# Identity products in TensorE's waits, context loaded first, rows' places signalled early, and block ends without a drain of GpSimd

**Trace summary.** How to read it: one execution, slowest core, us unless ns; L and a number is a source line. 1 busy time by engine, 2 the same in 40 slices (tenths; PEclk the granted TensorE clock), 3 DMA queues, 4 the chain that set the end, 5 groups by cost and what they waited for, 6 DMA issues and landing times. The chain is left out here.

```text
span 1757.1 us, 32995 instructions
## 1 busy us (share of the span) xinstructions
PE 1460.4 (83%) x11834; PEld 1103.5 (63%) x11834; DVE 948.9 (54%) x1942; ACT 720.2 (41%) x1585; POOL 557.7 (32%) x905
## 2 busy tenths in 40 slices
PE   4898769893789876999558999998759999999876
PEld 3565446582567534999335666665458787778755
DVE  2576455154865642222556677677336666666652
ACT  1465445331456631221126666666534333333211
POOL 2110016304655403000511346651016554445310
PEclk8799989997899988999669999999869999999876
DMA  5332085544766248996465545544040000000001
GB/s 143 79 87 51 2 322 222 201 139 161 200 151 144 62 161 318 338 344 252 154 155 136 131 102 123 122 111 111 2 140 14 19 32 32 32 31 25 2 7 48
DMA packets 95674, 215.39 MB, mean 123 GB/s; under 512 B 14528, under 2 KB 65088, under 8 KB 85920
## 3 DMA queue, kind: packets, MB, share of 16 engines
q1 hardware_dynamic: 80288, 184.51, 36.0%
q10 hardware_dynamic: 10624, 16.26, 2.5%
q0 software_dynamic: 4608, 12.59, 2.2%
HBM read 147.91 MB, written 65.40 MB: 121 GB/s over the span
## 5 line engine op out<-in xcount | busy, mean ns | idle before, releaser
L1066 DVE TENSOR_REDUCE a_sb_mx<-a_mx 128x4 f32<-128x1024 f32 x192 | 234.8, 1223 | 117.8 <-PE a_mx L886 115.2
L807 ACT ACTIVATE a_sb_probs<-a_ex 128x512 f32<-128x512 f32 x368 | 200.3, 599 | 149.4 <-PE a_ex L909 149.1
L1464 DVE RECIPROCAL a_sb_rden<-a_ot 128x256 f32<-128x256 f32 x64 | 111.1, 1737 | 44.2 <-PE a_ot L1341 44.2
L268 POOL DMA_INDIRECT a_sb_landing<-f_y_slots,g_pos x48 | 47.9, 997 | 264.1 <-POOLq L145 250.6
L909 PE MATMUL a_ex<-a_sb_QP,a_sb_KP 49*128 49x256 f32 x736 | 94.4, 333 | 29.2 <-ACT a_sb_probs L807 21.5
L922 PE MATMUL a_ot<-a_sb_probs,a_sb_v 128*32 128x256 f32 x1536 | 112.2, 413 | 7.5 <-ACT a_sb_probs L807 7.5
L886 PE MATMUL a_mx<-a_sb_KP,a_sb_QP 48*128 48x256 f32 x768 | 89.7, 311 | 31.7 <-DVE a_sb_mx L1066 21.2
L909 PEld LDWEIGHTS a_ex<-a_sb_QP,a_sb_KP 49*128 49x128 f32 x736 | 58.4, 191 | 81.2 <-issue 54.2
L1273 ACT ACTIVATE a_sb_whole<-a_gp 128x512 f32<-128x512 f32 x64 | 38.2, 597 | 170.5 <-PE a_gp L1293 170.5
L886 PEld LDWEIGHTS a_mx<-a_sb_KP,a_sb_QP 48*128 48x128 f32 x768 | 63.1, 198 | 43.8 <-DVE a_sb_mx L1066 25.8
L1449 DVE TENSOR_REDUCE a_sb_mx<-a_sc 128x2 f32<-128x256 f32 (+1 forms) x128 | 62.1, 547 | 43.4 <-PE a_sc L1310 43.1
(11 more groups left out here) (442 smaller groups left out, 3557.8 us busy)
## 6 DMA issues: line engine op xcount, KB each, us to landing
f_sb_wb<-f_w SPq DMA_DIRECT2D x20, 2052.0 KB, 10.7
a_q_moved<-a_sb_qs SPq DMA_DIRECT2D x24, 512.0 KB, 5.8
a_sb_QP<-a_q_moved SPq DMA_DIRECT2D x48, 256.0 KB, 4.4
a_k_moved<-a_sb_ks SPq DMA_DIRECT2D x16, 512.0 KB, 2.9
a_sb_KP<-a_k_moved SPq DMA_DIRECT2D x32, 256.0 KB, 5.6
a_sb_v<-g_values SPq DMA_DIRECT2D x8, 1024.0 KB, 5.5
a_sb_kvT<-ctxT SPq DMA_DIRECT2D x24, 256.0 KB, 3.7
a_sb_QP<-a_q_moved SPq DMA_DIRECT2D x48, 128.0 KB, 4.8
```

The lines of the kernel that those rows point to most:

```text
L807: act.activation(probs[:, group % 3, 2 * (u % 2) + par], ex_of(par, b, u)[:], ACT.Exp, scale=scale)\
L1066: dve.tensor_reduce(pair, MX[:], AX.X, ALU.max, negate=True).then_inc(mx_read, 1)
L1464: dve.reciprocal(rden[:, n], OT[n][:, 1, :])
```

**Starting point.**

| what | value |
| --- | --- |
| median of 3 runs | 1754.9 us (1749.53 to 1756.32) |
| profiled execution: its own time, its span | 1758.88 us, 1757.1 us |
| TensorE matmul busy | 1460.4 us, 83% of the span |
| TensorE granted clock, mean | 0.91 |
| VectorE, ScalarE, GpSimd busy | 948.9, 720.2, 557.7 us |

**Task.**

```python
x = x + _L0_xattn_ref(_layernorm(x), ctx_1024, ctx_1024, ...)   # a0: 16 heads of 16, one shared key/value head
x = x + _L0_ffn_ref(_layernorm(x), ...)                         # f0: 16 experts, 2 chosen by groups, plus a shared one
x = x + _L1_xattn_ref(_layernorm(x), ctx_1024, ctx_1024, ...)   # a1: retention with a decay mask, group norm, gate
x = x + _L1_ffn_ref(_layernorm(x), ...)                         # f1: 8 experts, the last chosen one counts
x = x + _L2_xattn_ref(_layernorm(x), ctx_1024, ...)             # a2: softmax attention with biases
x = x + _L2_ffn_ref(_layernorm(x), ...)                         # f2: attention on x itself, heads gated
x = x + _L3_xattn_ref(_layernorm(x), ctx_1024, ctx_1024, ...)   # a3: causal, 16 heads of 64
x = x + _L3_ffn_ref(_layernorm(x), ...)                         # f3: shared part; routed part if a weight is 1
```

**Modification.** It puts products of the identity with itself on TensorE at the head of stages, ahead of certain steps and at the ends of stages. It loads the context and the key and value weights of a1 and a2 ahead of the other weights and moves the first batch's key and value steps, and in a2 the keys' moves, forward. In f0 the scatter waits for `placed` instead of `routed`; the comparisons slot by slot in f0 and f1 become one instruction; batch 3's products on GpSimd go to VectorE. All blocks are opened with `no_gpsimd_drain=True`.

```diff
-    with nc.Block() as block:
+    with nc.Block(no_gpsimd_drain=True) as block:      # in every stage and start_semaphores
...
+def keep_awake(pe, g, out, n):
+    for _ in range(n):
+        pe.matmul(out[:, 0:P], g.ident[:], g.ident[:], start=True, stop=True)
...
 # load_x
+        @block.tensor
+        def _(pe):
+            pe.wait_ge(ident_in, 16)
+            keep_awake(pe, g, scratch, 40)
...
 def keys_first(steps):
     early = [("k", 0), ("v", 0)]
-    return [early[:1] + steps[0] + early[1:]] + [[u for u in step if u not in early] for step in steps[1:]]
+    at = steps[0].index(("gather", 1)) + 1
+    return [steps[0][:at] + early + steps[0][at:]] + [[u for u in step if u not in early] for step in steps[1:]]
...
 # attention16 (a0; a2 with f2, where arriving is true)
     if arriving:
-        steps = context_first([with_arrivals(i - 1, step) for i, step in enumerate(steps)])
+        steps = keys_first([with_arrivals(i - 1, step) for i, step in enumerate(steps)])
...
+    if arriving:
+        rest_moves = [m for m in moves if m not in (("k_out", 0), ("k_in", 0))]
+        at = rest_moves.index(("q_out", 0))
+        moves = rest_moves[:at] + [("k_out", 0), ("k_in", 0)] + rest_moves[at:]
...
+            for dst, src in context_loads:
+                sp.dma_start(dst, src).then_inc(context_weights_in, 16)
...
+            if arriving:
+                keep_awake(pe, g, MX[:, 0, 0, :], 28)
+            pauses = {("xT", 0): 20, ("xT", 1): 12, ("max0", 0): 14} if arriving else {("xT", 0): 18, ("max0", 0): 6}
             for step in steps:
                 for what, b in step:
+                    keep_awake(pe, g, MX[:, 0, 0, :], pauses.get((what, b), 0))
...
+            keep_awake(pe, g, EX[0][:, 0, :], 6)
...
 # attention64 (a3)
+            keep_awake(pe, g, SC[0][:, 0, 0, :], 24)
+            pauses = {("q0", 0): 13}
...
+            keep_awake(pe, g, SC[0][:, 0, 0, :], 8)
...
 # retention16 (a1)
+        context_loads = [by_k(wk, "wk"), by_k(wv, "wv")]
...
+            for dst, src in context_loads:
+                sp.dma_start(dst, src).then_inc(context_weights_in, 16)
...
                     sp.dma_start(kvT2[:, b % 2], io["ctxT"][b].rearrange("(k p) s -> p k s", p=P)).then_inc(kv_in[b % 2], 16)
+                    if b == 0:
+                        for dst, src in loads:
+                            sp.dma_start(dst, src).then_inc(weights_in, 16)
...
-            pe.wait_ge(weights_in, all_in)
+            keep_awake(pe, g, OT[0][:, 0, :], 28)
+            pe.wait_ge(context_weights_in, 32)
...
+            pauses = {("xT", 0): 26, ("g", 1): 26, ("T1", 0): 13}
...
+            keep_awake(pe, g, OT[0][:, 0, :], 6)
...
 # truncated_experts (f3): 16 at the head, 19 ahead of the count
+                keep_awake(pe, g, YB[0][:, 0, :], 16)
                 pe.wait_ge(router_in, 16 * 3)
...
+                keep_awake(pe, g, GP[0][:, 0, :], 19)
                 pe.wait_ge(any_ready, 1)
...
 # sorted_gated_experts (f0): 20 at the head, 16 ahead of the count, 20 at the end
-            with pool.Fori(0, B // 2) as b:
+            with pool.Fori(0, 3) as b:
                 shared_values(pool, b)
             pool.wait_ge(cleared, 16 * 2)
-            pool.wait_ge(routed, 1)
+            pool.wait_ge(placed, 1)
...
-            for sl in range(NS):
-                dve.tensor_scalar(cmp3[:, sl, :], tiles[:, 0, :], float(sl), None, ALU.is_le)
-            dve.drain()
-            dve.tensor_copy(g.pos[0][:], posf[:])
+            dve.drain()
+            dve.tensor_copy(g.pos[0][:], posf[:]).then_inc(placed, 1)
+            dve.tensor_tensor(cmp3, tiles[:, 1:2, :].broadcast_to([P, NS, E]),
+                              steps[:].rearrange("p (n a) -> p n a", a=1).broadcast_to([P, NS, E]), ALU.is_le)
...
 # sorted_experts (f1): 20 at the head, 8 ahead of the count, 58 ahead of the slots, 16 at the end
             values.project(pe, 4, 16)
+            keep_awake(pe, g, YB[1][:, 0, :], 58)
             values.all_read(pe)
```

More of the change, by code:

```diff
@@ L586, in attention16 @@
         over_rows = lambda a: a.rearrange("(a n) -> a n", a=1).broadcast_to([P, a.shape[0]])
-        first_loads, loads, later_loads = [], [], []
+        context_loads, first_loads, loads, later_loads = [], [], [], []
         for i, l in enumerate(L):
@@ L593, in attention16 @@
             early, late = (first_loads, loads) if i == 0 else (later_loads, later_loads)
-            early += [(l.wq[:], by_k(l.w["wq"])), (l.wk[:], by_k(l.w["wk"])), (l.bk[:], l.w["bk"])]
-            late += [(l.wv[:], by_k(l.w["wv"])), (l.wo[:], by_k(l.w["wo"]))]
+            of_context = arriving and i == 0
+            early += [(l.wq[:], by_k(l.w["wq"]))]
+            (context_loads if of_context else early).extend([(l.wk[:], by_k(l.w["wk"])), (l.bk[:], l.w["bk"])])
+            (context_loads if of_context else late).extend([(l.wv[:], by_k(l.w["wv"]))])
+            late += [(l.wo[:], by_k(l.w["wo"]))]
             if bias:
-                late += [(l.bv[:], over_rows(l.w["bv"])), (l.bo[:], over_rows(l.w["bo"]))]
+                (context_loads if of_context else late).extend([(l.bv[:], over_rows(l.w["bv"]))])
+                late += [(l.bo[:], over_rows(l.w["bo"]))]
                 if not l.router:
@@ L602, in attention16, with has_context_weights @@
         first_all, all_in, later_all = 16 * len(first_loads), 16 * len(loads), 16 * len(later_loads)
+        context_all = 16 * len(context_loads)
+        def has_context_weights(eng, b):
+            if not arriving:
+                return False
+            if b == 0:
+                eng.wait_ge(context_weights_in, context_all)
+            return b == 0
         def has_first(eng, b):
@@ L616, in attention16, with load_first @@
         start_semaphores(nc, sems, [])
-        block = ctx.enter_context(nc.Block())
+        block = ctx.enter_context(nc.Block(no_gpsimd_drain=True))
         @block.sync
         def _(sp):
-            for dst, src in first_loads:
-                sp.dma_start(dst, src).then_inc(first_in, 16)
+            for dst, src in context_loads:
+                sp.dma_start(dst, src).then_inc(context_weights_in, 16)
+            def load_first():
+                for dst, src in first_loads:
+                    sp.dma_start(dst, src).then_inc(first_in, 16)
             def load_rest():
@@ L665, in maxima_in @@
                         .then_inc(neg_in[i], 16)
-            if routed(0):
-                load_rest()
             if not arriving:
-                sp.wait_ge(fixed, 2)
+                load_first()
+                sp.wait_ge(fixed, 1)
             for what, b in moves:
-                if what == "q_in" and b == 0 and arriving:
-                    sp.wait_ge(fixed, 2)
+                if what == "k_in" and b == 0 and arriving:
+                    sp.wait_ge(fixed, 1)
                 if what == "ctx":
@@ L688, in _ @@
                 if what == "ctx" and b == 0:
+                    if arriving:
+                        load_first()
                     load_rest()
+                if what == "q_in" and b == 1:
+                    load_later()
         @block.gpsimd
         def _(pool):
-            fill_ones = lambda: pool.memset(v4[:, :, :, :, 16:32], 1.0).then_inc(fixed, 1)
+            fill_ones = lambda: pool.memset(v4[:, :, :, :, 16:32], 1.0).then_inc(ones_fixed, 1)
             if not arriving:
@@ L735, in _ @@
                                            ALU.mult).then_inc(q_rooted, 1)
-                    elif what == "v" and bias:
+                    elif what == ("xT" if b == 0 else "v") and bias:
                         has_weights(pool, b)
@@ L791, in _ @@
                     elif what == "k" and not shared_kv:
-                        has_first(act, b)
+                        if not has_context_weights(act, b):
+                            has_first(act, b)
                         split_rows("k", b, kf, ks, k_split, k_out, of(b).bk)
+                        if b == 0 and L[-1].router:
+                            make_softplus()
                     elif what == "k":
@@ L1589, in retention16 @@
         row = lambda a: a.rearrange("(a n) -> a n", a=1).broadcast_to([P, D])
-        loads = [(t[:], w[n].rearrange("(k p) n -> p k n", p=P))
-                 for t, n in ((wq, "wq"), (wk, "wk"), (wv, "wv"), (wg, "wg"), (wo, "wo"))]
-        loads += [(turn[:], io["c_turn"]), (tables[:], io["c_tables"]), (gb[:], row(w["gb"])), (bo[:], row(w["bo"]))]
+        by_k = lambda t, n: (t[:], w[n].rearrange("(k p) n -> p k n", p=P))
+        context_loads = [by_k(wk, "wk"), by_k(wv, "wv")]
+        loads = [by_k(wq, "wq"), (turn[:], io["c_turn"]), (tables[:, 2:4], io["c_tables"][:, 2:4]), (tables[:, 0:2], io["c_tables"][:, 0:2]),
+                 by_k(wg, "wg"), by_k(wo, "wo"), (gb[:], row(w["gb"])), (bo[:], row(w["bo"]))]
         all_in = 16 * len(loads)
         start_semaphores(nc, sems, [])
-        block = ctx.enter_context(nc.Block())
```

(26 more changed lines are left out.)

71 lines of the change are left out of this document (44 added, 27 removed).

**Forecast.** TensorE was taken to bound the middle of each stage, with the change acting at the joints where it waits; 4 + 7 + 16 + 11 + 6 = 44 us, less 4, gave 1715 us, range 1688 to 1740.

**Effect.** About level: a run takes 0.48% less time than it did.

| | before | after |
| --- | --- | --- |
| median | 1755.57 us (12 runs, 1745.78 to 1760.41) | 1746.88 us (12 runs, 1741.69 to 1758.84) |
| ratio to before, 95% interval | | 0.9952 (0.9931 to 0.9973) |
| profiled execution: its own time, its span | 1758.88, 1757.1 us | 1747.94, 1746.3 us |
| TensorE matmul busy | 1460.4 us, 83% | 1553.0 us, 89% |
| TensorE granted clock, mean | 0.91 | 0.943 |

The account below looks back on a forecast made before the run.

Parts of the forecast that it names:

- The context loaded ahead of the other weights: Second and third attention stages: key and value products move out of the way, gaining an estimated 4 and 7 us.
- Identity products, so that each stage begins at the higher clock: Stage joints: identity products in TensorE's waits let each stage begin at the higher clock, 16 us over eight joints.
- The stretch of the last stage that was to run at the higher level half the time: Last stage, 15 us with TensorE busy at granted clock 0.50: half the time at the higher level returns about 4 us.
- The drain of GpSimd: Block ends: leaving the drain out gains an estimated 0.6 us each, 11 us over some 18 ends.
- The 7.5 us from the end of the last vector work to the next issue: Joint with last vector work at 402.95 us: next issue 7.5 us after that work ended, two block ends between.
- Rows' places signalled early and one comparison instead of many: Expert stages: placing rows earlier and one comparison instead of 48 and 24 small ones give 6 us more.
- Products that overstay their wait: Deduction from the summed gain for identity products that last longer than the wait they fill: 4 us.
- the sum: Whole kernel: 4 + 7 + 16 + 11 + 6 = 44 us gained, less 4 for overstaying products, giving 1715 us.
- The counter-case: TensorE's in-order queue: 487 identity products, 60 to 107 us, use up the gain; about 1768 us; chance of slower 0.05.

**Why the prediction was right in its direction and wrong in its size.**

The direction was right, the size not: 40 us were forecast, 8.7 us measured, with a median of 1746.9 us above the range's end of 1740. A gain of over 0.5% had been given a chance of 0.86; by the ratio of 0.9952 it is just under that.

The main cause: the change won its leads at the joints, and most of them ended behind work that it had itself put ahead in the queues of in-order engines. In the second attention stage TensorE reached the values of its second batch 5.1 us earlier, then ran 26 identity products for 6.4 us with nothing left to wait for, and reached the first scores 0.3 us later than before. In the first expert stage a product moved from GpSimd to VectorE stood behind the routing, and TensorE waited 4.4 us for it. In the third attention stage keys and values were put ahead of the rows on VectorE and GpSimd, and the normalised rows came 20.3 us after the stage's start instead of 11.2; with the old order back it was 16.9. This last loss is seen in the head of the stage only: the whole stage was no shorter with the old order back (443.5 us against 442.4 in one profile each). With these taken back, and 24 products instead of 58 ahead of the slots in the second expert stage, the kernel took 1730.4 us, 0.983 (0.978 to 0.988) of the kernel before; the change as it was gives 0.995 (0.993 to 0.997).

Point by point:

- The context loaded ahead of the other weights, 4 us in the second attention stage and 7 in the third: the mechanism was right, the size not. The waits for the context of 23.9 and 15.6 us shrank to 0.4 and 2.3. In the second attention stage this is worth 2.1 us to the first scores when no product stands in the way. In the third the first maxima came 44.2 us after the start before, 42.3 with the change, and 36.1 with the rows ahead of keys and values and no products. Of these 8.1 us, 3.1 were left some 110 us after the stage's start; with the change as it was 0.3 were.
- Identity products, so that each stage begins at the higher clock, 16 us over eight joints: wrong in size. Only the heads of the last two stages kept what the products bought, 3.0 and 3.4 us. The stretch of the last stage that was to run at the higher level half the time still ran at 0.51. Without any identity product the kernel took 0.996 (0.9925 to 0.9995) of the time before, with all 487 it took 0.995: within these intervals gain and cost cancel.
- The drain of GpSimd, estimated at 0.6 us for each of 18 block ends, 11 us: wrong in size; no row showed the 0.6 us. With the drain alone left out of the kernel before, the gaps between stages shrank by 3.0 us in sum, over 2 of them at one joint, and the ratio was 0.9985 (0.9958 to 1.0012). The 7.5 us from the end of the last vector work to the next issue were read as drain; 5.5 us of them are still there without it.
- Rows' places signalled early and one comparison instead of many, 6 us: there, but eaten. The lead in the first expert stage had grown from 1.5 to 2.9 us when TensorE's wait for the product moved to VectorE turned it into a lag of 2.1. With that product back on GpSimd the stage took 182.4 us instead of 186.6, in one profile each.
- Products that overstay their wait, 4 us taken off: somewhat low (5.4 us at the first scores of the second attention stage, near 1 us in the length of the second expert stage).

The step that failed is the sum, "44 us, of which I take off 4 for products that overstay". It took identity products for the only thing that could stand in the way. The diff also moved a product to VectorE and put keys and values ahead of the rows, and no term held these: the first cost 4.2 us of its stage's length, the second 2.5 us at the first maxima with products in the queue and 7.3 without any. Beside that two terms were too large: the drain, 11 us, measured 3.0, and the clock, 16 us, 6.4 at the two heads that kept it.

The counter-case, 60 to 107 us of products that use up the gain, had the right mechanism. Most of the products fell into real waits, so only a few us of them are seen to reach the path, though one costs more than was thought: 0.23 us at the higher clock, where 0.12 had been estimated. The estimate halved the time of one of the eight records of a query step, as an identity product has half the columns. But the four instructions of that step stand in the trace as eight records, and an identity product as two, so the estimate was half of a product's price.

The Trainium skill, page "TensorE: Matmul & The Clock Gate", section "Step-by-step: what each phase is for", says that products stay in program order and only weight loads are pulled ahead of them. The trace agrees: the gate's products, which followed the values at once both before and with this run of identity products left out, waited 6.4 us behind it.

What stays open: of the difference between the change and the kernel with the four places taken back (16 us by the medians, some 22 by the ratios) about 10 us are seen in stages; where the rest comes from, one profile of each can't settle. None of the four places was timed by itself, but for the order in the third attention stage without any product, where the trace and not the interval decides. Nor is it shown why the normalised rows of that stage, with the old order back, still came 16 to 17 us after its start instead of 11.2: the first gathered rows landed 9.4 and 9.8 us after the start instead of 6.2, in kernels that have VectorE's 5.18 us fill of the key tile moved to the head of the stage, and no run moves the fill back alone.

**What to carry to other kernels.**

A filler in an in-order queue is free only while the wait behind it is longer than the filler. Size it from the wait that is left after everything else in the change has moved, and look in the new trace for fillers with no wait behind them. When a load is brought forward, bring forward only what waits for it: what uses that load should stand behind the work that is ready first, on every engine that walks the same list. A higher mean clock or a busier TensorE says little about the time when the filler itself makes it up.

**What the runs showed of the hardware.**

- An identity product, 128 by 128 in f32, takes 0.23 us even at the granted clock of 1.00: 28 in a row took 6.49 us. It stands in the trace as two records (56 for the 28), as the four 256-column instructions of a query step stand as eight. By the record it is 0.116 us for 128 columns and 0.249 for 256 (1.99 us for eight): about half the time for half the columns. Who prices an instruction by one record of it has half the price. The 487 products are about 112 us of TensorE's time at that clock, where 60 to 107 had been estimated for both clocks; by whole instructions that estimate would have been 121 to 219.
- The clock that products buy doesn't last. In the second attention stage a run of them at 1.00 ended at 424.6 us, TensorE then stood for 2.3 us, and the query products that followed ran at 0.50 from 427.2 to 437.5 us, at 3.75 us for eight records, as without any products (windows of after at the end of this section: stretch, length, busy time of TensorE, its weight loads, VectorE, ScalarE and GpSimd, granted clock, DMA share, GB/s). In the last stage the clock fell to 0.51 from 1700 us on, though TensorE had been busy for 3.58 of the 3.60 us from 1691.8 and for 4.43 of the 4.60 us from 1695.4.
- The same first stage took 200.8 and 206.5 us in two kernels that are the same there, at a mean granted clock of 0.92 and 0.90. A difference of 5 us between single executions of a stage can't be read as an effect here.
- With 2 MB of weights issued 0.8 us ahead of a store of values, and 2 MB more 0.9 us behind it, the engine that waits for the store went on 10.7 us after its issue; before, with the weights 0.1 and 2.4 us behind it, it was 7.3. The Trainium skill, page "DMA: Bandwidth & Descriptors", section "Issuing engines are not separate DMA queues", says that transfers issued by different engines run on the same 16 DMA engines and interleave; the trace agrees, since weights and store were issued by different engines, and the store's wait grew by 3.4 us.
- Of the drains of GpSimd at block ends, most cost nothing that the gaps between stages show; of the 3.0 us found, over 2 lay at the joint of the first expert stage and the second attention stage.

```profile
408.25:414.70 6.45, 6.45 (x56) 6.30 (x56) 2.90 (x4) 0.00 (x0) 4.58 (x5) 1.00 0.73 210
418.65:424.60 5.95, 5.95 (x53) 5.77 (x51) 4.19 (x18) 0.60 (x1) 4.43 (x6) 1.00 0.95 314
427.20:437.50 10.30, 8.79 (x23) 6.30 (x22) 8.46 (x29) 1.82 (x3) 8.28 (x9) 0.50 0.32 93
```
